# Spreading the weight preparation of the first stage over many image tiles

## The edit

The bias products move from one place (all 17 before tile 20) to two per tile from tile 12 on; the transpose for `zc` follows at tile 21. The six scalings, all before tile 24 until now, come one per tile from tile 24 to 29. The 17 additions or copies come four per tile from tile 30 on, the copy of `zc` at tile 34. The centring products start at tile 40 instead of 32, their copies at 42 instead of 34, still one for every second tile. No instruction of the arithmetic is added or left out; each bias product now signals for itself.

```diff
-    AT_ZC, AT_BIAS, AT_SCALE, AT_CUTS, AT_CUTS_KEPT = 16, 20, 24, 32, 34
+    AT_ZC, AT_BIAS, AT_SCALE, AT_SHIFT, AT_CUTS, AT_CUTS_KEPT = 14, 12, 24, 30, 40, 42
...
-            def biases():
-                pe.wait_ge(weights_in, 48)
-
-                for n, (name, _, shift) in enumerate(FOLDED):
-                    rows = slice(0, C if name in STACKED else P)
-                    mm = pe.matmul(bank[BANKS][:, n:n + 1], w(name)[rows, :], col(shift)[rows, :], start=True, stop=True)
-                mm.then_inc(bias_mm, 1)
+            def bias(n):
+                if n == 0:
+                    pe.wait_ge(weights_in, 48)
+                name, _, shift = FOLDED[n]
+                rows = slice(0, C if name in STACKED else P)
+                pe.matmul(bank[BANKS][:, n:n + 1], w(name)[rows, :], col(shift)[rows, :], start=True,
+                          stop=True).then_inc(bias_mm, 1)
+
+            def turn_zc():
                 pe.wait_ge(zc_made, 1)
                 pe.transpose(bank[BANKS + 1][:, 0:P], zc_t, consts[:, K_ID:K_ID + P]).then_inc(zc_mm, 1)
...
             for t in range(NT):
-                if t == AT_BIAS:
-                    biases()
+                for n in range(max(2 * (t - AT_BIAS), 0), min(2 * (t - AT_BIAS) + 2, len(FOLDED))):
+                    bias(n)
+                if 2 * (t - AT_BIAS) == len(FOLDED) + 1:
+                    turn_zc()
                 if t >= AT_CUTS and t % 2 == 0 and (t - AT_CUTS) // 2 < len(cuts):
                     cut((t - AT_CUTS) // 2)
                 turn(t)
...
-            def scale():
-                dve.wait_ge(bias_mm, 1)
-                for names, _, scale, _, _ in FOLDS:
-                    dve.tensor_scalar(columns(names), columns(names), col(scale), None, ALU.mult).then_inc(scaled, 1)
-                for n, (name, b, _) in enumerate(FOLDED):
-                    if b:
-                        made = dve.tensor_tensor(core.bias[:, n:n + 1], bank[BANKS][:, n:n + 1], col(b), ALU.add)
-                    else:
-                        made = dve.tensor_copy(core.bias[:, n:n + 1], bank[BANKS][:, n:n + 1])
-                    made.then_inc(bias_sb, 1)
+            def scale(f):
+                names, _, factor, _, _ = FOLDS[f]
+                if f == 0:
+                    dve.wait_ge(bias_mm, len(FOLDED))
+                dve.tensor_scalar(columns(names), columns(names), col(factor), None, ALU.mult).then_inc(scaled, 1)
+
+            def shift(n):
...
+            def place():
                 dve.wait_ge(zc_mm, 1)
                 dve.tensor_copy(w("zc"), bank[BANKS + 1][:, 0:P]).then_inc(placed, 1)
...
-                if t == AT_SCALE:
-                    scale()
+                if AT_SCALE <= t < AT_SCALE + len(FOLDS):
+                    scale(t - AT_SCALE)
+                for n in range(max(4 * (t - AT_SHIFT), 0), min(4 * (t - AT_SHIFT) + 4, len(FOLDED))):
+                    shift(n)
+                if t == AT_SHIFT + 4:
+                    place()
                 dve.wait_ge(turned, t + 1)
                 dve.bn_stats(core.stats[:, t, :], bank[t % BANKS][:, :]).then_inc(counted, 1)
```

More of the change, by code:

```diff
@@ L355, in _ @@
         def _(dve):
-            def scale():
-                dve.wait_ge(bias_mm, 1)
-                for names, _, scale, _, _ in FOLDS:
-                    dve.tensor_scalar(columns(names), columns(names), col(scale), None, ALU.mult).then_inc(scaled, 1)
-                for n, (name, b, _) in enumerate(FOLDED):
-                    if b:
-                        made = dve.tensor_tensor(core.bias[:, n:n + 1], bank[BANKS][:, n:n + 1], col(b), ALU.add)
-                    else:
-                        made = dve.tensor_copy(core.bias[:, n:n + 1], bank[BANKS][:, n:n + 1])
-                    made.then_inc(bias_sb, 1)
+            def scale(f):
[4 more added lines that the diff above has]
+            def shift(n):
+                b = FOLDED[n][1]
+                if b:
+                    made = dve.tensor_tensor(core.bias[:, n:n + 1], bank[BANKS][:, n:n + 1], col(b), ALU.add)
+                else:
+                    made = dve.tensor_copy(core.bias[:, n:n + 1], bank[BANKS][:, n:n + 1])
+                made.then_inc(bias_sb, 1)
+            def place():
                 dve.wait_ge(zc_mm, 1)
```

## The computation

```python
x = x + _L0_conv_ref(_gn(x), ...)
x = x + _L1_conv_ref(_gn(x), ...)
x = x + _L2_conv_ref(_gn(x), ...)
x = x + _L3_conv_ref(_gn(x), ...)

def _gn(v, G=32, eps=1e-05):      # mean and variance of each group over the whole image
    ...

def _L2_conv_ref(x, norm_in_w, norm_in_b, g_in_w, p_in_w, g_out_w, norm_out_w, norm_out_b, p_out_w):
    xn = layer_norm(x, norm_in_w, norm_in_b)
    g_in = jax.nn.sigmoid(jnp.einsum('bijc,dc->bijd', xn, g_in_w))
    p_in = jnp.einsum('bijc,dc->bijd', xn, p_in_w)
    pg = p_in * g_in
    a = pg[..., :C]
    b = pg[..., C:]
    tri = jnp.einsum('bikc,bjkc->bijc', a, b)
    out = layer_norm(tri, norm_out_w, norm_out_b)
    out = jnp.einsum('bijc,dc->bijd', out, p_out_w)
    gate = jax.nn.sigmoid(jnp.einsum('bijc,dc->bijd', xn, g_out_w))
    return out * gate
```

## The kernel as it stood

| | us |
|---|---|
| median of 3 runs | 1596.15 (1595.29 to 1603.28) |
| the profiled execution, its own time | 1594.58 |
| span of its trace | 1592.8 |
| busy over the whole span: PE, DVE, ACT, POOL | 1358.8, 1202.0, 1001.4, 448.3 |
| first statistics instruction of the first stage starts at | 13.0 |
| last statistics instruction of the first stage starts at | 65.5 |
| aggregation of the statistics (L435) starts at | 67.06 |

### Profiler output for the unedited kernel

One profiled execution on the slowest core, in us unless ns is written; L12 is line 12 of the kernel. 1 busy time (PEld: TensorE's weight loads), 2 busy tenths in 40 slices (PEclk: granted clock), 3 DMA queues, 4 the chain that ended last, 5 costly groups with the idle time before them and its releaser, 6 DMA issues. The chain is left out here.

```text
span 1592.8 us, 26462 instructions
## 1 busy us (share of the span) xinstructions
PE 1358.8 (85%) x9020; PEld 743.7 (47%) x9025; DVE 1202.0 (75%) x2033; ACT 1001.4 (63%) x1614; POOL 448.3 (28%) x387
## 2 busy tenths in 40 slices
PE   5767797878796997799979998898889979996987
PEld 5516332222583332245559997222245537772443
DVE  5743677699698786789957777897699968997664
ACT  4685588734344887668856666556668765663655
POOL 5400398320000893320000000685320000002665
PEclk9897899999898998999989999898999999996999
DMA  9368210046785220379998886894078989996997
GB/s 347 126 187 302 94 53 1 1 142 199 260 300 202 80 93 1 133 268 345 339 330 295 302 308 222 299 359 183 13 281 342 345 327 371 418 414 213 390 399 297
DMA packets 152692, 381.60 MB, mean 240 GB/s; under 512 B 15728, under 2 KB 15984, under 8 KB 152432
## 3 DMA queue, kind: packets, MB, share of 16 engines
q1 hardware_dynamic: 140176, 356.64, 61.8%
q10 hardware_dynamic: 12384, 23.28, 4.0%
HBM read 191.11 MB, written 188.74 MB: 238 GB/s over the span
## 5 line engine op out<-in xcount | busy, mean ns | idle before, releaser
L1162 PE MATMUL banks<-work 128*128 128x256 f32 x1408 | 335.3, 386 | 22.1 <-DVE work L1233 11.8
L1162 PEld LDWEIGHTS banks<-work 128*128 128x128 f32 x1408 | 262.1, 195 | 68.7 <-issue 17.8
L714 PE MATMUL banks<-work,w 64*64 64x512 f32 x2048 | 262.6, 603 | 12.4 <-DVE work L941 9.6
L1517 POOL TENSOR_TENSOR xT<-xT,work 128x512 f32<-128x512 f32 x192 | 241.1, 1270 | 63.7 <-DVE work L1563 61.3
L941 DVE SCALAR_TENSOR_TENSOR work<-banks,bias,work 128x512 f32<-128x512 f32 x256 | 188.4, 748 | 37.9 <-PE banks L714 31.1
L830 ACT ACTIVATE work<-banks,bias 128x512 f32<-128x512 f32 x256 | 171.6, 685 | 55.8 <-PE banks L714 55.6
L1192 ACT COPY work<-banks 128x512 f32<-128x512 f32 x176 | 103.1, 586 | 141.5 <-PE banks L1162 140.5
L1563 DVE SCALAR_TENSOR_TENSOR work<-banks,bias,work 128x512 f32<-128x512 f32 x192 | 141.9, 747 | 45.4 <-ACT work L1489 27.6
L1332 POOL MEMSET work<- 32x2048 bf16 x4 | 7.2, 1799 | 562.6 <-issue 463.6
L1259 DVE TENSOR_TENSOR work<-work 128x512 f32<-128x512 f32 x176 | 120.9, 687 | 58.4 <-ACT work L1192 57.3
L714 PEld LDWEIGHTS banks<-work,w 64*64 64x64 f32 x2048 | 104.9, 134 | 127.6 <-DVE work L941 79.9
(11 more groups left out here) (168 smaller groups left out, 2143.4 us busy)
## 6 DMA issues: line engine op xcount, KB each, us to landing
hidden_rows<-work SPq DMA_DIRECT2D x128, 512.0 KB, 4.0
work<-hidden_rows SPq DMA_DIRECT2D x120, 512.0 KB, 6.6
products<-work SPq DMA_DIRECT2D x88, 512.0 KB, 3.9
work<-products SPq DMA_DIRECT2D x88, 512.0 KB, 5.1
work<-gate_rows SPq DMA_DIRECT2D x64, 512.0 KB, 5.9
work<-hidden SPq DMA_DIRECT2D x40, 512.0 KB, 5.8
work<-in_x SPq DMA_DIRECT2D x32, 512.0 KB, 4.9
gate_rows<-work SPq DMA_DIRECT2D x32, 512.0 KB, 3.3
```

What stands on the lines that cost most here:

```text
L714: mm = pe.matmul(out[side, :], w(name)[rows, side], h[rows, t % H, :], start=True, stop=True)
L1162: mm = pe.matmul(ZB[c % 2][:, r * N:r * N + N], a[:, kk, rows_of(r, c)], x[:, kk, :], start=(kk == 0), stop=(kk == 1))
L1517: pool.tensor_tensor(columns(t), columns(t), term[:, t % RING, :], ALU.add).then_inc(x_sb, 1)
```

## A guess before measuring

Image loads, and almost as tightly TensorE, were taken to bound the first stage up to about 30 us. Savings of 2.1 us of TensorE idling and about 1 us of clock made 3 us: 1593.0 us, range 1589.0 to 1597.0.

## Measured

The edit hardly moved the run time (-0.31%).

| | before | after |
|---|---|---|
| median of 20 runs each, us | 1594.91 | 1589.35 |
| lowest to highest | 1583.04 to 1603.28 | 1582.87 to 1596.76 |
| span of the profiled execution | 1592.8 | 1581.0 |
| aggregation of the statistics starts at | 67.06 | 62.71 |

The ratio of the times is 0.9969 with a 95% interval of 0.9955 to 0.9984, so the change saves 4.9 us (2.6 to 7.2). The spans of the two profiled executions differ by 11.8 us, but a second trace of the changed kernel had a span of 1588.0 us, 7.0 us above its first. The spans of single executions are therefore too loose for this question. It came 4.35 us earlier. The next layer's aggregation came at 274.5 us before and at 270.6 us after, 3.9 us earlier, so most of the gain is handed on.

What follows compares the result with a forecast made beforehand.

Steps and rivals of the forecast that it cites:

- the main step: First stage, behind VectorE's scalings and additions (32.84 to 37.92 us): 2.1 us of TensorE's 3.81 us stop goes.
- the part that was to bring all of the 3 us: Spreading VectorE's scalings and additions in the first stage: 2.1 us less TensorE idle time, about 1 us less lowered clock.
- the part that was put at nothing: Moving the bias products earlier in the first stage: same work, loads carried by input buffers, no gain counted.
- The moved bias products are the same work, in a stretch in which 12 tiles of input buffers carry the loads: First stage: moving the bias products leaves their work unchanged while buffered tiles carry the loads; nothing counted in the sum.
- The image loads as the limit up to 30 us, and TensorE as a near limit at 0.64 us a tile: First stage to about 30 us: loads bind, TensorE almost as tightly (0.64 us a tile against VectorE's 0.60).
- TensorE's stop of 3.81 us behind the VectorE block: After 35.56 us TensorE stands; about 1.7 us was to stay, 2.1 us to go, plus about 1 us of clock.
- VectorE's work stays the same 5.08 us: First stage: the scalings and additions, held from 32.84 to 37.92 us before, cost VectorE the same total when spread.
- Later centring products delay nothing: First stage: moving the centring products later costs no time, as their results are not needed until the later stages.
- The strongest way to the other side: VectorE behind from tile 24 to 34, TensorE loaded from 12, centring nearer the end: stage ends 2 us later, 1598 us.

## Afterwards

### Why the prediction was right in the direction and wrong in the cause

The prediction said 1593.0 us, 3 us less than before, with 1589.0 to 1597.0 us as its range. Measured were 1589.35 us against 1594.91 us, a gain of 4.9 us (2.6 to 7.2). Faster, and within 0.5%, was right; the size was low and the main step missed. That the time still fell into the range, 0.35 us above its lower end, is in part luck: the part that was to bring all of the 3 us brought about 1.3 us at the end of the first stage, and the part that was put at nothing brought about 3.

**What made the kernel faster:** the 17 bias products no longer stand in one block. In the kernel before, that block held TensorE for 4.20 us; VectorE had finished tiles for only 1.37 us of it and then stood for 3.48 us. VectorE is the engine that the rest of the stage waits for, so this was lost for good. TensorE takes 0.51 us for a tile and VectorE 0.60 us, and this small lead pays for side work only while VectorE has tiles to work on. Spread out, a tile with its two products took TensorE 0.88 us in the mean (eight tiles in 7.04 us), and VectorE's waits between the start of the products and the first scaling were 0.22 and 0.42 us. The products themselves became no cheaper (4.51 us in nine pieces). With the products spread two per tile and nothing else changed, the statistics were complete 2.91 us earlier (64.15 against 67.06 us), and the kernel took 0.9978 of its time (0.9959 to 0.9998). The next layer's statistics were complete 4.3 us earlier (270.2 against 274.5 us). The rest of the change, without the spread bias products, gave 1.24 us at the end of the first stage (65.82 us), and the kernel took 0.9985 of its time (0.9964 to 1.0006), which does not tell it from no change; the next layer's statistics came at 274.5 us, as before.

**"The moved bias products are the same work, in a stretch in which 12 tiles of input buffers carry the loads": this step failed.** The input buffers kept the loads going, but they stand ahead of TensorE. What was needed was a reserve behind it, of finished tiles for VectorE, and it held 1.37 us of work, against a block of 4.20 us. The term was put at zero and measured 2.97 us (the first scaling started at 29.87 instead of 32.84 us). It was the spreading that did this and not the earlier place: with the block whole but moved up to tile 12, VectorE still stood for 3.54 us and the first scaling started at 32.26 us. The lowered clock behind such a block adds to the loss, but is not its core: the wait of 3.48 us followed a block at full clock.

**The image loads as the limit up to 30 us, and TensorE as a near limit at 0.64 us a tile: wrong.** In the kernel before VectorE worked without a pause from 16.45 to 26.52 us, with the DMA engines full, so the loads kept it fed. The row behind the 0.64 us, nine tiles in 5.76 us, lay in part in a stretch of lowered clock (0.50 from 31 to 32 us, 0.60 from 32 to 34 us). At full clock the changed kernel did nine tiles in 4.57 us, 0.51 us each. VectorE needs 0.60 us each and is the slower. That VectorE limits shows in the run with six more scalings: 3.19 us of added work made the statistics 4.23 us later (3.34 us against the second trace of the changed kernel).

**TensorE's stop of 3.81 us behind the VectorE block, of which 2.1 us and 1 us of clock were to be saved: oversized.** The stop did shrink to pieces of at most 0.54 us, but nine of them came to 3.1 us, so 0.7 us of it went and not 2.1. Moreover TensorE stood because VectorE was busy with work that it has to do anyhow, and with 0.51 against 0.60 us a tile TensorE can catch up. What this part is worth is the stretch from first scaling to aggregation: 34.22 to 34.31 us in three traces with the block, 32.82 to 33.10 us in four with the scalings spread, about 1.3 us less instead of 3. That these 1.3 us reach the end of the kernel is not shown.

Why it is worth anything is seen in part. About half of it is waits: between the two marks VectorE waited for TensorE 3.40, 3.77 and 4.00 us in the three traces with the block, 3.06 or 3.07 us in the four with the scalings spread. The other half is that VectorE's own instructions filled less time, 28.83 to 29.11 us instead of 29.30 to 29.77 us, so "VectorE's work stays the same 5.08 us" held only nearly; why was not tested. As to the waits: in the kernel with only the bias products spread the clock was 0.50 after the stop. Two tiles then took 1.94 us (1.04 us at full clock), and the first centring product, due right there, took 1.91 us instead of 1.02. VectorE used up its tiles and waited 1.12 us; the changed kernel has no such wait there. This part also has the centring products eight tiles later, and how much of the 1.3 us is the later place, how much the clock and how much the stop was not separated.

The two levels of the clock agree with the Trainium skill, page "TensorE: Matmul & The Clock Gate", section "What's actually happening", which gives the array's clock as 2.4 GHz when busy and 1.2 GHz when idle: whole stretches here read 1.00 or 0.50, and in stretches of 1 us the traces show values between only where the clock changes. The condition does not: here the clock also fell to 0.50 while TensorE counted as busy (told below), and the measurement decides.

**"Later centring products delay nothing": held, nearly.** VectorE's waits beside them between 46 and 54 us are 1.36, 0.23, 0.66 and 0.54 us before and 1.63, 0.23, 0.66 and 0.54 us after, 0.3 us more. TensorE's wait before the third of these products grew from 0.68 to 1.86 us, and to 4.2 us where VectorE had six scalings more. The strongest way to the other side, a VectorE that lags without a pause, came true as a fact (busy for all of 30 to 40 us) but not as a loss: a limiting engine that never pauses loses nothing.

### What to carry to other kernels

Find the engine that limits the stretch, and look at what makes it wait, not at the longest stop of its neighbours. A stop of the faster engine that the limiting one causes is mostly harmless; a block of small side work on a faster engine in front of it is not, unless enough finished tiles lie between the two. Such work is best spread, so that the faster engine goes on delivering between the pieces and its lead and the finished tiles pay for them together. The pieces need not be smaller than the lead: here they cost TensorE some 0.37 us a tile (0.88 against 0.51 us) against a lead of 0.09 us, for nine tiles. Putting the block where the limiting engine already has a backlog as long as the block is the other way; no run here tried it, as the backlog before tile 12 was 1.86 us against a block of 4.41 us.

### What the hardware showed that was not expected

The clock fell though TensorE counted as busy. In all four traces with the 34 one-column instructions in a block (two of before, one with the block put back before tile 20, one with it before tile 12), the granted clock went to 0.50 during the block (three traces) or about 1 us behind it (one), with PE busy for all of every microsecond since the block's start and PEld for 0.97 or more. In the four traces with the products in pairs between tiles, it was 1.00 from 20 to 30 us. The Trainium skill, page "Trainium Kernel Development and Optimization", section "Performance Expectations", calls matmul busy time a bad metric for how close a kernel is to roofline; these traces agree in that a full PE row does not tell the pace, with 10.00 us busy of 10 at clock 0.83 from 20 to 30 us where the block stood before tile 12. The page's reason is that matmuls are pipelined; here it is the clock.

Where the fall comes differs from one execution to the next: in one trace of before behind the block (4.20 us), in the other inside it (5.12 us), which moved the end of the stage by 1.58 us. One trace per kernel, with marks that move by 1.58 us, carries the 3 us of the main cause, but not the 1.3 us of the smaller one; that rests on seven traces whose distances between two marks differ by at most 0.3 us within each kind.

VectorE's statistics instruction takes 0.68 us by itself but follows its like after 0.60 us: eight take 4.87 us.
